# Rows through DRAM, heads prepared two ahead, and the mixing moved from VectorE to PE in an attention kernel

**Profiler page.** The page is one execution under the profiler, slowest core; times in us unless marked ns, Lnnn a source line. Parts: engine busy times, 40 slices in busy tenths (PEclk is TensorE's granted clock), DMA queues, the critical chain, the costliest instruction groups (busy, mean ns, idle before and its releaser), DMA issues.

```text
span 1634.7 us, 25054 instructions
## 1 busy us (share of the span) xinstructions
PE 1318.3 (81%) x7040; PEld 832.5 (51%) x7040; DVE 1181.2 (72%) x1831; ACT 983.0 (60%) x2612; POOL 763.7 (47%) x935
## 2 busy tenths in 40 slices
PE   4358887899779886898869997799877988789885
PEld 3125454556446554565535554465545655456563
DVE  1356796688768885787957887678876788678873
ACT  1156675666657665656647675566666666576670
POOL 0135445445535553553545464445544445364560
PEclk9569898999879987899988998899988999899997
DMA  4243334434244333433434442443334334344410
GB/s 134 54 104 87 72 87 97 94 71 114 47 104 94 89 96 77 92 81 75 101 78 91 94 101 64 104 94 76 98 70 94 83 89 104 64 92 94 110 34 16
DMA packets 101159, 139.74 MB, mean 85 GB/s; under 512 B 17160, under 2 KB 51080, under 8 KB 101008
## 3 DMA queue, kind: packets, MB, share of 16 engines
q1 hardware_dynamic: 100992, 137.90, 37.1%
q10 hardware_dynamic: 16, 0.02, 0.0%
HBM read 15.15 MB, written 4.21 MB: 12 GB/s over the span
## 4 chain that ended last, share of the span: by engine, by line
PE 39%; SPq 24%; DVE 18%; issue 10%; DMA 4%; ACT 4%; POOL 1%; DVEq 0%; ACTq 0%; POOLq 0%
PE aux L964 29%; PE scores L964 10%; SPq L415 6%; SPq L394 5%; DVE nmax L857 5%; SPq L395 5%; SPq L402 4%; DMA queries<-stage 4%; DVE probs L824 3%; ACT probs L648 2%; SPq L408 2%; DVE stats L735 1%; DVE xh L750 1%; DVE stage L897 1%; SPq L384 1%
## 5 line engine op out<-in xcount | busy, mean ns | idle before, releaser
L502 POOL TENSOR_SCALAR probs<-probs,coef 128x512 f32<-128x512 f32 x768 | 568.0, 761 | 545.5 <-DVE coef L819 545.5
L648 ACT ACTIVATE probs<-scores,nmax 128x512 f32<-128x512 f32 x1024 | 694.4, 693 | 176.5 <-DVE nmax L857 148.5
L857 DVE TENSOR_REDUCE nmax<-scores 128x2 f32<-128x1024 f32 x512 | 618.7, 1219 | 225.6 <-PE scores L964 217.9
L964 PE MATMUL scores<-keys,queries 128*128 128x512 f32 x1024 | 416.1, 494 | 133.6 <-DMA queries<-stage 98.7
L964 PE MATMUL aux<-ident,probs 128*128 128x128 f32 x3072 | 424.9, 293 | 25.9 <-DVE stage L897 10.0
L964 PEld LDWEIGHTS aux<-ident,probs 128*128 128x128 f32 x3072 | 377.6, 152 | 83.9 <-issue 41.3
L964 PEld LDWEIGHTS scores<-keys,queries 128*128 128x128 f32 x1024 | 177.7, 205 | 273.4 <-issue 202.8
L557 ACT ACTIVATE AT<-aux 128x512 f32<-128x512 f32 x256 | 154.2, 602 | 215.2 <-PE aux L964 213.7
L824 DVE SCALAR_TENSOR_TENSOR probs<-probs,coef 128x512 f32<-128x512 f32 x256 | 236.7, 925 | 5.8 <-POOL probs L502 5.8
L648 ACT ACTIVATION_READ_ACCUMULATOR probs<-scores,nmax 128x1 f32 x1024 | 215.9, 211 | 0.0
L516 POOL TENSOR_TENSOR q4m<-q,M 128x512 f32<-128x512 f32 x128 | 159.8, 1269 | 95.0 <-DMA M<-ohT 95.0
(11 more groups left out here) (125 smaller groups left out, 981.7 us busy)
## 6 DMA issues: line engine op xcount, KB each, us to landing
queries<-stage SPq DMA_DIRECT2D x512, 128.0 KB, 2.7
q<-qT SPq DMA_DIRECT2D x256, 64.0 KB, 2.2
M<-ohT SPq DMA_DIRECT2D x128, 128.0 KB
keys<-kT SPq DMA_DIRECT2D x128, 128.0 KB, 2.7
xn<-x SPq DMA_DIRECT2D x8, 512.0 KB, 4.6
rules<-ohT SPq DMA_DIRECT2D x256, 4.0 KB
xs<-x SPq DMA_DIRECT2D x8, 512.0 KB, 5.5
out<-xh SPq DMA_DIRECT2D x8, 512.0 KB, 3.6
```

The costliest lines, as they stand in the source:

```text
L502: last = nc.gpsimd.tensor_scalar(e, e, coef[:, h % 2, t, s:s + 1], 1.0, ALU.mult, ALU.mult)
L648: e = nc.scalar.activation(probs[:, w % 2, t, s, :], tile[:, n, :], ACT.Exp, bias=nmax[:, w % 2, t, s:s + 1], accum_out=den[:, w % 2, t, s ...
L857: nc.vector.tensor_reduce(nmax[:, w % 2, t, s0:s0 + 2], tile[:], X, ALU.max, negate=True).then_inc(nmax_ready, 1)
L964: return nc.tensor.matmul(out_, lhs, rhs, start=start, stop=stop, **kw)
```

**Old kernel.**

- time, median of 3 runs: 1635.36 us (1630.25 to 1641.29)
- profiled execution: 1636.58 us, span 1634.7 us
- PE busy: 1318.3 us (81%)
- DVE (VectorE) busy: 1181.2 us (72%)
- ACT (ScalarE) busy: 983.0 us (60%)
- POOL (GpSimd) busy: 763.7 us (47%)
- granted PE clock, mean: 0.904 of full
- chain that ended last: PE 39%, sync queue (SPq) 24%, DVE 18%, issue 10%, DMA 4%, ACT 4%

**Computes.**

```python
logits = einsum('hbtd,dn->hbtn', q, Wgate); scores = softmax(logits)
w, idx = top_k(scores, 2); w = w / sum(w); idx = idx + S        # S = 2 fixed copies
full = sum(one_hot(idx, 6) * w[..., None]); full[..., :S] = 1 / S
rw = full / sum(full); mask = rw != 0
qe, ke = einsum(q, Wq_exp), einsum(k, Wk_exp)                   # R = 6 copies per head
qe, ke, ve = qe * mask, ke * mask, broadcast(v) * mask
attn = softmax(einsum('rbqhd,rbkhd->rbhqk', qe, ke) / D ** 0.5)
o = einsum('rbhqk,rbkhd->rbqhd', attn, ve)
o = einsum('rbthd,rbth->bthd', o, rw) * silu(h @ Wg)
x = x + ga * (o @ Wo)
x = x + gb * (ternary(layernorm(x) * (1 + cb) + sb) @ w_rram.T)
```

**Change tried.** Preparation: q, k (with its low part) and the mask rows of a batch are stored to DRAM once, and the loads of `q4`, `M`, `rules` and `keys` read them from there; `q4` is loaded by one issue where it was four, `rules` by two where it was four. `keys`, `queries` and `rules` have four buffers, and a head's preparation lies two heads ahead; heads 0 and 1 of the next batch are prepared in head 7, and none in head 6. Mixing: GpSimd scales all four exps, VectorE's `mix` is gone, and PE transposes and adds four instead of three.

```diff
+PREPARES = ((2,), (3,), (4,), (5,), (6,), (7,), (), (H, H + 1))
+DEPTH = 4
 TURNED_TAKEN, FOLD, FOLD_TAKEN = (5, 6), (6, 0), (6, 1)
-MIX_FROM = 4
-SUMS = SLOTS - 1
...
+def prepares(kind, w):
+
+    scores, _, after = KINDS[kind]
+    return [divmod(n, H) for n in PREPARES[w % H] if (scores if n + H * (w // H) < H else after)]
+
...
-    (0, 0): [("AT", 6, 0, -1)], (0, 2): [("qx", 1, 0), ("v", 0, 0)], (0, 3): [("AT", 6, 1, -1)],
+    (0, 0): [("AT", 6, 0, -1)], (0, 2): [("qx", 2, 0), ("v", 0, 0)], (0, 3): [("AT", 6, 1, -1)],
...
-    (6, 0): [("AT", 4, 0, 0)], (6, 1): [("AT", 4, 1, 0)], (6, 2): [("qx", 7, 0)], (6, 3): [("AT", 4, 2, 0), ("k", 0, 1)],
-    (7, 5): [("AT", 5, 3, 0)], (7, 7): [("PV", 2, 0)],
+    (7, 5): [("AT", 5, 3, 0), ("qx", 1, 1)], (7, 7): [("PV", 2, 0)],
+    (6, 0): [("AT", 4, 0, 0)], (6, 1): [("AT", 4, 1, 0)], (6, 3): [("AT", 4, 2, 0), ("k", 0, 1)],
...
-        keys = sb("keys", [P, 2, T], F32R)
-        queries = sb("queries", [P, 2, SLOTS, T], F32R)
+        keys = sb("keys", [P, DEPTH, T], F32R)
+        queries = sb("queries", [P, DEPTH, SLOTS, T], F32R)
...
-        rules = sb("rules", [P, 2, T], BF16)
+        rules = sb("rules", [P, DEPTH // 2, 2, T], BF16)
+
+        q_rows = nc.dram_tensor("q_rows", (NB, HID, T), F32, kind="Internal").ap()
+        k_rows = nc.dram_tensor("k_rows", (NB, HID, 2, T), F32, kind="Internal").ap()
+        mask_rows = nc.dram_tensor("mask_rows", (NB, 3 * H * NE, T), BF16, kind="Internal").ap()
...
+                    sp.dma_start(rules[rule_rows(h % 2, n), h % DEPTH // 2, :, :],
+                                 mask_rows[bass.ds(b, 1), 3 * NE * h:3 * NE * (h + 1)].rearrange(
+                                     "b (k e) t -> (b e) k t", e=NE)[:, n::2 - n, :]).then_inc(rules_loaded[h % DEPTH], 16)
...
-                for g in range(HG):
-                    sp.dma_start(q4[D * g:D * (g + 1), h % 2, :], qT[rows, h // HG, :]).then_inc(q4_loaded[h % 2], 16)
+                sp.dma_start(q4[:, h % 2, :], rows_in(q_rows, b, D * h, D).broadcast_to((HG, D, T))
+                             ).then_inc(q4_loaded[h % 2], 16)
...
+                sp.dma_start(dst[bass.ds(b, 1)].rearrange("b (k p) t -> p (b k) t", p=P), src).then_inc(sem_, 16)
...
+                def load_for_masking(rel, h):
+
+                    if rel == 0 or h >= 2:
+                        aux_is_full(sp, i, kind, ("qx", h - 2, rel))
+                    elif scores_:
+                        aux_is_full(sp, i, kind, ("qx", H - 2 + h, 0))
+                    load_q4(i + rel, h)
                     if h >= 2 or (rel == 1 and scores_):
                         sp.wait_ge(q_masked, (i + rel) * (2 * H) + 2 * (h - 1))
+                    load_masks(i + rel, h)
+
+                def scores_are_past(rel, h):
+
+                    if h >= DEPTH:
+                        sp.wait_ge(scores_full, (i + rel) * TILES + STEPS * (h - DEPTH + 1))
+                    elif (before if rel == 0 else scores_):
+                        sp.wait_ge(scores_full, (i + rel - 1) * TILES + STEPS * (H + h - DEPTH + 1))
...
+                    if w == H - 2 and after:
+
+                        taken(sp, i, kind, ("q", KC - 1, 1))
+                        store_rows(q_rows, i + 1, qT[:], q_stored)
+                        taken(sp, i, kind, ("oT", 1))
+                        sp.dma_start(mask_rows[bass.ds(i + 1, 1)].rearrange("b r t -> (b r) t"), ohT[:]
+                                     ).then_inc(masks_stored, 16)
+                        sp.wait_ge(q_stored, (i + 1) * 16 + 16)
+                        sp.sem_inc(sp_passed, 1)
+                        sp.wait_ge(masks_stored, (i + 1) * 16 + 16)
+                        sp.sem_inc(sp_passed, 1)
+                    if w == H - 1 and after:
+
+                        sp.wait_ge(k_low, (i + 1) * KC + KC)
+                        sp.dma_start(k_rows[bass.ds(i + 1, 1)].rearrange("b (k p) l t -> p (b k) l t", p=P),
+                                     kT[:].bitcast(F32)).then_inc(k_stored, 16)
+                        sp.wait_ge(k_stored, (i + 1) * 16 + 16)
+                        sp.sem_inc(sp_passed, 1)
+                    for rel, h in prepares(kind, w):
+                        scores_are_past(rel, h)
+                        load_rules(i + rel, h)
+                        load_keys(i + rel, h)
+                    if w < H - 1:
+                        for rel, h in prepares(kind, w + 1):
+                            load_for_masking(rel, h)
+                    for rel, h in prepares(kind, w):
...
-                    for s in range(SUMS):
+                    for s in range(SLOTS):
                         e = probs[:, h % 2, t, s, :]
                         last = nc.gpsimd.tensor_scalar(e, e, coef[:, h % 2, t, s:s + 1], 1.0, ALU.mult, ALU.mult)
...
-                    nxt, rel = (w + 1) % H, (w + 1) // H
-                    prepares = (rel == 0 and scores_) or (rel == 1 and after)
+                    todo = prepares(kind, w)
                     if w == 3 and before:
                         root(i - 1, 1)
-                    if prepares:
-                        mask_queries(rel, nxt)
-                    back, h = mixing(w - 1)
+                    for rel, h in todo[:1]:
+                        mask_queries(rel, h)
+                    back, g = mixing(w - 1)
                     mixes = (back == 0 and scores_) or (back == -1 and before)
                     if mixes:
-                        pool.wait_ge(coef_ready, (i + back) * H + (h + 1))
+                        pool.wait_ge(coef_ready, (i + back) * H + (g + 1))
                         pool.sem_inc(pool_passed, 1)
                     for t in range(QT):
-                        if w == 4 and t == 2 and after:
-                            root(i + 1, 0)
+                        if t == 2:
+                            if w == 4 and after:
+                                root(i + 1, 0)
+                            for rel, h in todo[1:]:
+                                mask_queries(rel, h)
                         if mixes:
-                            scale_slots(back, h, t)
+                            scale_slots(back, g, t)
                     if w == 6 and after:
                         low_of_k(0)
                         low_of_k(1)
...
-                                    all_loaded(q4_loaded, Q4)
+                                    act.wait_ge(q_stored, (i + 1) * 16)
...
-                def mix(h, t):
-
-                    acc = probs[:, h % 2, t, 0, :]
-                    return nc.vector.scalar_tensor_tensor(acc, probs[:, h % 2, t, SUMS, :],
-                                                          coef[:, h % 2, t, SUMS:SLOTS], acc, ALU.mult, ALU.add)
...
-                        pe.wait_ge(mixed, b * (H * QT) + (n * QT + t + 1))
+                        pe.wait_ge(scaled, b * (H * QT) + (n * QT + t + 1))
                         for k in range(QT):
-                            for s in range(SUMS):
+                            for s in range(SLOTS):
                                 last = mm(ps[:, P * k:P * (k + 1)], probs[:, n % 2, t, s, P * k:P * (k + 1)],
-                                          ident[:], s == 0, s == SUMS - 1, is_transpose=True)
+                                          ident[:], s == 0, s == SLOTS - 1, is_transpose=True)
```

More of the change, by code:

```diff
@@ L276, in build @@
         masks_loaded = [sem("masks_loaded_even"), sem("masks_loaded_odd")]
-        rules_loaded = [sem("rules_loaded_even"), sem("rules_loaded_odd")]
+        rules_loaded = [sem(f"rules_loaded{k}") for k in range(DEPTH)]
         q4_loaded = [sem("q4_loaded_even"), sem("q4_loaded_odd")]
-        keys_loaded = [sem("keys_loaded_even"), sem("keys_loaded_odd")]
-        queries_loaded = [sem("queries_loaded_even"), sem("queries_loaded_odd")]
+        keys_loaded = [sem(f"keys_loaded{k}") for k in range(DEPTH)]
+        queries_loaded = [sem(f"queries_loaded{k}") for k in range(DEPTH)]
+        q_stored = sem("q_stored")
+        k_stored = sem("k_stored")
+        masks_stored = sem("masks_stored")
         k_low = sem("k_low")
@@ L311, in build @@
         scaled = sem("scaled")
-        mixed = sem("mixed")
         xq_ready = sem("xq_ready")
@@ L316, in build @@
         pool_passed = sem("pool_passed")
+        sp_passed = sem("sp_passed")
         FIRST_DMAS, LATER_DMAS = 4, 5
-        MASKS, RULES, Q4, KEYS, QUERIES = 16 * S, 16 * 2 * S, 16 * HG, 16 * 2, 16 * 2 * SLOTS
+        MASKS, RULES, Q4, KEYS, QUERIES = 16 * S, 16 * S, 16, 16 * 2, 16 * 2 * SLOTS
         def rule_rows(a, n):
@@ L325, in build, with loads @@
         block = ctx.enter_context(nc.Block())
-        def loads(i, h, each):
-            return i * (each * H // 2) + each * (h // 2 + 1)
+        def loads(i, h, each, depth=2):
+            return i * (each * H // depth) + each * (h // depth + 1)
         def aux_is_full(eng, i, kind, item):
@@ L378, in load_gate, with rows_in, load_masks @@
                              ).then_inc(gate_loaded, 16)
```

(76 more changed lines are left out.)

**Estimate beforehand.** PE was taken to fill most of the loop, 162.48 of 192 us per batch. Terms -13 - 6 - 4 + 13 = -10 us per batch, -80 over eight, some 5 back at start and end: 1560 us, between 1505 and 1635.

**Outcome.** New time over old: 1.0251, so slower.

The changed kernel takes 1676.52 us (1673.63 to 1686.32, 4 runs) against 1637.13 us before (median of four runs, the three of the table above and one more): 1.0251 times as long, 95% interval 1.0219 to 1.0283. It is 2.5% slower where 1560 us, 4.6% faster, was forecast. The profiled execution took 1673.63 us, span 1671.8 us, with PE's mean granted clock at 0.921 of full (0.904 before).

What follows compares the result with a forecast made beforehand.

Steps and rivals of the forecast that it cites:

- the gaps at the turn of the batch: Where one batch gives way to the next: 13 of the 17 us PE idles from 814 to 874 us were to go.
- The clock: After the gaps PE runs at a lower granted clock; closing them gives back about 6 us of busy time per batch.
- The price of the mixing: Per batch: four more transposes on 32 tiles, 15.6 us, cost PE 13; VectorE's lost mixes save 4 in routing and normalising.
- GpSimd's added scales: 32 more scales of 0.761 us per batch on GpSimd, 24 us, in a half-used window: off the path.
- The start and the end: Some 5 us lost there, as rows pass through DRAM and the last heads wait for GpSimd.
- The strongest way to the other side: PE bounds nearly everywhere, DRAM round trip delays next batch's first masked query, half the gaps close: near 1665 us; slower 0.12.
- the transposes' full 125 us: Part of the slower case: with PE the bound nearly everywhere, the added transposes cost their full 125 us.

**Why the prediction was wrong.**

The forecast was 1560 us and the kernel took 1676.5. What went wrong is mainly the order of the sync queue where one batch gives way to the next. The changed kernel prepares two heads of the next batch in head 7 on one queue, whose waits hold up everything behind them. It stores k to DRAM, waits until the store has landed (11 us), issues rules and keys of both heads, then the queries of both, and only then the q rows and masks of head 2. In the traced turn PE stood still three times: 5.0 us for the masked query of head 0, 10.25 us behind the late queries of head 0, and 5.3 us for the masked query of head 2. With the same instructions in another order on that queue, the queries of head 0 and the loads for head 2 ahead of the wait, the kernel took 1576.6 us, 3.5% less than before: the order is worth 100 us. Turning back the mixing alone gives 29 us and leaves the kernel, at 1647.1 us, still 12 us slower than before.

- **That the gaps at the turn of the batch would mostly close, for 13 us plus 6 us of clock per batch, is the step that failed.** It counted what the old preparation cost and took the new one, being earlier, to cost nothing. The preparation alone, with the old mixing, took 1647.1 us, 12 us more than before, where this step alone would give about 150 us less. Heads 1 to 6 did get shorter (139.0 to 132.4 us per batch), as the waits that it was meant for went: PE's waits for queries in front of the scores fell from 98.7 us in all to 9.4. Heads 7 and 0 got longer (49.3 to 57.7 us), because the preparation of head 1 had moved into head 7 beside that of head 0, behind a store that had not existed. A second head's preparation in one head's time is no depth for the first two heads: q, k and masks of the next batch are made in heads 5 and 6 as before, and the loads of its first heads cannot come ahead of that.
- **The clock** was to give back time as the gaps closed. With the gaps moved, the granted clock was 0.64 to 0.86 of full in the stretches from 836 to 884 us of one turn, and came back to full behind them. With the preparation alone its mean over the profiled execution was 0.893, against 0.904 before.
- **The price of the mixing, 13 us on PE less 4 us on VectorE, so 9 us per batch or some 70 in all, had the right sign and was too high.** Sixteen transposes take 1.90 us in a full stretch where twelve took 1.46, 0.44 us per tile, 113 us over 256 tiles. Of that the time shows about 3 us with the old preparation (ratio 1.0017, interval 0.9998 to 1.0035), 29 us with the new one and 26 us with the new one reordered. With the same new preparation the transposes' busy time rose by 105 us (409.9 to 515.4), PE's whole busy time by 70 (1316.7 to 1386.6) and the time by 29. The 35 us between the first two numbers are a gain that the prediction did not count: with the new mixing PE's mean granted clock was higher, 0.921 against 0.893, and its other work got shorter (the product of keys and queries 476 ns on average against 493). It was so with the old preparation too (0.922 against 0.904, 487 ns against 494). The rest of the transposes filled idle time and took the place of waits for VectorE, whose busy time fell from 1173 to 1007 us.
- **That GpSimd's added scales are off the path** held: it still waits 365 us in all for the coefficients. What PE came to wait for on GpSimd was the masked query, and GpSimd waited for that on the loads of masks.
- **The start and the end, put at 5 us,** took 14.7: the first head ends 13.4 us later, by the same order on the queue. With the queue reordered it ends at 100.5 us, against 111.8 with the change and 98.4 before.
- **The strongest way to the other side** was named with its place, the masked query of the next batch's first head behind a round trip through DRAM, and with about the right time (1665 us, without a sum; its terms, with half of the gaps closed, give some 1657). For the reason that was luck: the wait for that query is the gap of 5.0 us, it was 6.4 us before, without the round trip, and it stays, at 6.0, when the queue is reordered. The two other waits come from the order of the issues, and the transposes' full 125 us, which made up the rest of that time, never showed.

So against the forecast the preparation, with the start and the end, came out 159 us dearer (12 us lost where 147 were to be won) and the mixing 43 us cheaper (29 us where 72 were put): together the 116 us between 1560 and 1676.

Within the stall, two further parts were measured, each against the changed kernel. Loading the keys from SBUF, without store and wait, gave 39 us; the queue then reached the queries sooner, but PE's wait for the masked query of head 2 grew from 5.3 to 11.4 us. Loading q by four issues instead of one that repeats the rows gave 26 us. Of the 5.9 us by which the three gaps of the traced turn shrank, 3.8 are those of the gap behind the store of k, which came after these loads and landed in 7.1 us instead of 11.0. The Trainium skill ("DMA: Bandwidth & Descriptors", Rules for kernel authors) says that an access pattern whose outermost dimension is a short repeat of c copies keeps a DMA on at most c of the 16 engines; by that rule the single issue runs on at most four. The trace agrees, with the DMA engines two to three tenths busy at some 100 GB/s while these loads and those of the masks were under way. Each of four separate issues landed in 2.0 us.

Two points stay open. The masks load with four rows outermost too and were not tried in another form, though by the profile it is their landing that ends GpSimd's wait. And why the mixing costs more with the new preparation than with the old is read from the head lengths alone: per batch, heads 1 to 6 pay 1.7 us for it under the old preparation and 2.1 under the new one, while the heads at the turn gain 1.3 us from it under the old and lose 1.1 under the new; with the queue reordered the two are a loss of 4.9 and a gain of 2.4.

**What to carry to other kernels.**

A queue that issues in order is a resource on the path like an engine: before work is moved to an earlier place on it, write down what will stand behind each of its waits, and who needs that first. A change of depth helps only where the data exist earlier; at a seam, where they are made late, two heads' loads come to lie in one head's time, and there the order of issue decided 100 us. And two changes made together are worth measuring apart: one of these two, the mixing, cost 3 us alone and 29 beside the other.

**What the runs showed of the hardware.**

GpSimd's scaling of a 128x512 tile took 761 ns on average before, 753 and 763 ns in the two kernels that kept VectorE's mix, and 701 to 709 ns in the kernels without it; its masking of q went from 1269 to 1163 ns with the change. VectorE's mix reads two tiles in SBUF. Counted one by one in the trace of the kernel before, the 234 scales that ran while a mix ran took 878 ns on average and the other 534 took 709; of the maskings, 56 took 1405 ns and the other 72 took 1163. The Trainium skill ("GPSIMD Engine Reference", Specifications) says that GpSimd shares its SBUF interfaces with VectorE and is in contention with VectorE's instructions of two SBUF inputs. These numbers agree. So part of the scales that GpSimd took over paid for itself: a third more scales cost 22% more busy time (568.0 to 695.2 us).

The masks, four rows spread over 128 partitions, were loaded at about 25 GB/s from SBUF before, with the DMA engines some two tenths busy, and from DRAM together with q at about 100 GB/s.
